# Attention layers of a graph network: products padded to 128 active rows, weight rows loaded one turn later

### Which function is being tuned?

```python
def _gatv2(x, edge_index, edge_attr, Wl, bl, Wr, br, We, att, bias_out):
    src, dst = (edge_index[0], edge_index[1])
    xl = x @ Wl + bl
    xr = x @ Wr + br
    e = edge_attr @ We
    m = xl[src] + xr[dst] + e
    m = jax.nn.leaky_relu(m, NEG_SLOPE)
    logits = m @ att
    mx = jax.ops.segment_max(logits, dst, num_segments=n)
    ex = jnp.exp(logits - mx[dst])
    den = jax.ops.segment_sum(ex, dst, num_segments=n)
    alpha = ex / (den[dst] + 1e-16)
    out = jax.ops.segment_sum(xl[src] * alpha[:, None], dst, num_segments=n)
    return out + bias_out
```

### Which lines change?

Weight rows, the edge weights' matrix, the picks and the parts of the score get 128 partitions, with zeros (or products with zeros) beyond their own 9 or 12 rows; the constant of the "far" product is spread over 128 rows; in the relation stage the last third of the table is padded from 64 to 128 rows. No product has more columns than before, and none is added. On SyncE the weight rows are loaded at lead 7 instead of 8, after the zeroing of their tile, and the wait for the loads and `records_in` move from lead 7 to lead 6.

```diff
-        own_b, far_b = sb(top, "own_b", [P, P], BF16), sb(top, "far_b", [1, P], BF16)
+        own_b, far_b = sb(top, "own_b", [P, P], BF16), sb(top, "far_b", [P, P], BF16)
...
-                nc.vector.memset(k.far_b[:, :], -BIG)
+                nc.vector.memset(k.far_b[:, :], -BIG / P)
...
+                nc.vector.memset(k.rel2[NTYPE:P, D:2 * D], 0.0)
...
-    LOAD, HERE, SENT, FREE = 8, 7, 3, 0
+    LOAD, WEIGHT, HERE, SENT, FREE = 8, 7, 6, 3, 0
...
-        weight = sb("weight", [9, S, GE], BF16)
+        weight = sb("weight", [P, S, GE], BF16)
...
-        pick, parts_t, which = sb("pick", [3 * KG, KG, P], BF16), sb("parts_t", [3 * KG, 2, P], BF16), sb("which", [16, KG])
+        pick, parts_t, which = sb("pick", [P, KG, P], BF16), sb("parts_t", [P, 2, P], BF16), sb("which", [P, KG])
...
-                    sp.dma_start(weight[:, u, :], k.wrows[:, bass.ds(e0, GE)]).then_inc(loads_in[u], 16)
+
+                def weigh_in(g, a):
+                    if isinstance(g, int) and a == 0:
+                        sp.wait_ge(k.stage["weights_zeroed"], 1)
+                    u = a % S
+                    sp.dma_start(weight[0:9, u, :], k.wrows[:, bass.ds(moved + (g + a) * GE, GE)]).then_inc(loads_in[u], 16)
...
-                skewed(sp, (FREE, free), (LOAD, load), (HERE, here), (SENT, send), counts=now, turn=S, total=NGA, exact=True)
+                skewed(sp, (FREE, free), (LOAD, load), (WEIGHT, weigh_in), (HERE, here), (SENT, send), counts=now, turn=S, total=NGA, exact=True)
...
+                nc.vector.memset(weight[:, :, :], 0.0).then_inc(k.stage["weights_zeroed"], 1)
+                nc.vector.memset(parts_t[:, :, :], 0.0)
...
-                    nc.scalar.activation(parts_t[:, b, :], parts_ps[b], ACT.Copy).then_inc(parts_taken, 1)
+                    nc.scalar.activation(parts_t[0:3 * KG, b, :], parts_ps[b], ACT.Copy).then_inc(parts_taken, 1)
...
-                    nc.tensor.matmul(spread_ps[b], k.far_b[:, :], k.ones_b[0:1, 0:1].to_broadcast([1, GE]), start=True, stop=False,
+                    nc.tensor.matmul(spread_ps[b], k.far_b[:, :], k.ones_b[:, 0:1].to_broadcast([P, GE]), start=True, stop=False,
...
-                        last = nc.tensor.matmul(near_ps[b][:, span], kind_t[0:NTYPE, h, span], k.rel2[0:NTYPE, D:2 * D],
+                        last = nc.tensor.matmul(near_ps[b][:, span], kind_t[:, h, span], k.rel2[:, D:2 * D],
```

More of the change, by code:

```diff
@@ L193, in program @@
             "exp_in", "weighed", "shrink", "prob_turned", "prob_ready",
-            "records_in", "rows_here", "rows_free", "joined", "rested", "parted", "parts_turned", "parts_taken")}
+            "records_in", "rows_here", "rows_free", "weights_zeroed", "joined", "rested", "parted", "parts_turned", "parts_taken")}
         k.rows_in = [sem(f"rows_in{u}") for u in range(U)]
@@ L1927, in gat_edges @@
         work, prob_t = (spare[:, i:i + n * GE].rearrange("p (b c) -> p b c", b=b) for i, n, b in ((0, 1, KG), (GE, 2, 2)))
-        att8, term, left, *split = (k.staging_t[0:p, i * D:(i + 1) * D] for i, p in enumerate((P, 9, 9, 9, 9, 9)))
+        att8, term, left, *split = (k.staging_t[0:p, i * D:(i + 1) * D] for i, p in enumerate((P,) * 6))
         term, split, even = term.bitcast(BF16)[:, 0:D], [t.bitcast(BF16)[:, 0:D] for t in split], sb("even", [P, 1])
         raw, line, score = sb("raw", [P, 2, KG]), sb("line", [P, 2, KG]), sb("score", [P, 2, 3, KG])
-        pick, parts_t, which = sb("pick", [3 * KG, KG, P], BF16), sb("parts_t", [3 * KG, 2, P], BF16), sb("which", [16, KG])
+        pick, parts_t, which = sb("pick", [P, KG, P], BF16), sb("parts_t", [P, 2, P], BF16), sb("which", [P, KG])
         gmax, before, bounded, factor = sb("gmax", [P, 1]), sb("before", [P, U]), sb("bounded", [P, U]), sb("factor", [P, U])
@@ L1993, in _ @@
                 link = lambda ins: k.link(dve, ins)
-                link(nc.vector.tensor_tensor(which[:, :], k.ident[0:16, 0:KG], k.ident[0:16, KG:2 * KG], ALU.add))
-                link(nc.vector.tensor_tensor(which[:, :], which[:, :], k.ident[0:16, 2 * KG:3 * KG], ALU.add))
+                nc.vector.memset(weight[:, :, :], 0.0).then_inc(k.stage["weights_zeroed"], 1)
+                nc.vector.memset(parts_t[:, :, :], 0.0)
+                link(nc.vector.tensor_tensor(which[:, :], k.ident[:, 0:KG], k.ident[:, KG:2 * KG], ALU.add))
+                link(nc.vector.tensor_tensor(which[:, :], which[:, :], k.ident[:, 2 * KG:3 * KG], ALU.add))
                 for q in range(KG):
-                    nc.vector.tensor_scalar(pick[:, q, :], k.ones_b[0:3 * KG, :], which[0:3 * KG, q:q + 1], None, ALU.mult)
-                split3(nc, link, split[0][:, :], split[1][:, :], split[2][:, :], We[0:9, :], left[:, :])
+                    nc.vector.tensor_scalar(pick[:, q, :], k.ones_b[:, :], which[:, q:q + 1], None, ALU.mult)
+                split3(nc, link, split[0][:, :], split[1][:, :], split[2][:, :], We[:, :], left[:, :])
                 nc.vector.tensor_scalar(att8[:, :], att[:, :], 0.8, None, ALU.mult)
                 nc.vector.scalar_tensor_tensor(work[:, 0, :], We[:, :], 0.2, att[:, :], ALU.mult, ALU.mult, accum_out=even[:, :])
-                link(nc.vector.tensor_tensor(which[0:9, 0:3], k.ident[0:9, 0:9:3], k.ident[0:9, 1:9:3], ALU.add))
-                link(nc.vector.tensor_tensor(which[0:9, 0:3], which[0:9, 0:3], k.ident[0:9, 2:9:3], ALU.add))
-                link(nc.vector.tensor_scalar(term[:, :], split[0][:, :], which[0:9, 0:1], None, ALU.mult))
+                link(nc.vector.tensor_tensor(which[:, 0:3], k.ident[:, 0:9:3], k.ident[:, 1:9:3], ALU.add))
+                link(nc.vector.tensor_tensor(which[:, 0:3], which[:, 0:3], k.ident[:, 2:9:3], ALU.add))
+                link(nc.vector.tensor_scalar(term[:, :], split[0][:, :], which[:, 0:1], None, ALU.mult))
                 for i in (1, 2):
-                    link(nc.vector.scalar_tensor_tensor(term[:, :], split[i][:, :], which[0:9, i:i + 1], term[:, :], ALU.mult, ALU.add))
+                    link(nc.vector.scalar_tensor_tensor(term[:, :], split[i][:, :], which[:, i:i + 1], term[:, :], ALU.mult, ALU.add))
                 link(nc.vector.memset(k.acc[:, :, :], 0.0))
```

### What did one profiled run look like?

One profiled execution on the slowest core, in us unless ns is written; L12 is line 12 of the kernel. 1 busy time (PEld: TensorE's weight loads), 2 busy tenths in 40 slices (PEclk: granted clock), 3 DMA queues, 4 the chain that ended last, 5 costly groups with the idle time before them and its releaser, 6 DMA issues. The chain is left out here.

```text
span 11302.9 us, 278737 instructions
## 1 busy us (share of the span) xinstructions
PE 9162.4 (81%) x57517; PEld 6272.7 (55%) x57518; DVE 7118.0 (63%) x29786; ACT 4067.8 (36%) x8284; POOL 6175.2 (55%) x6542
## 2 busy tenths in 40 slices
PE   3799999777777778867888888888888688888887
PEld 2344555456556667745555555555555466666665
DVE  6677777766667778753344444444445777777777
ACT  4466666511111112322222233333333444444444
POOL 5777777377777773233333333433342566666664
PEclk6555555676777779966666566666677788888888
DMA  5455555343444447611111111111110211111111
GB/s 172 121 144 147 149 150 151 107 114 109 111 114 115 116 120 231 206 35 30 31 30 30 30 30 30 31 30 30 29 31 17 51 45 44 45 45 44 45 44 44
DMA packets 1004744, 903.33 MB, mean 80 GB/s; under 512 B 689489, under 2 KB 748241, under 8 KB 1003732
## 3 DMA queue, kind: packets, MB, share of 16 engines
q0 software_dynamic: 243504, 527.67, 16.4%
q10 hardware_dynamic: 309878, 261.00, 8.2%
q1 hardware_dynamic: 450734, 109.26, 4.5%
HBM read 664.32 MB, written 248.93 MB: 81 GB/s over the span
## 5 line engine op out<-in xcount | busy, mean ns | idle before, releaser
L1984 POOL DMA_INDIRECT a_far<-attention_table,a_rows x1568 | 1480.9, 944 | 2412.4 <-DMA a_weight<-weight_rows 2021.8
L2269 POOL DMA_INDIRECT r_far<-node_table,r_rows x1568 | 1490.5, 951 | 921.9 <-DMA r_rows<-message_records 466.8
L1749 POOL DMA_INDIRECT message_records<-hs,f_pos x1564 | 1516.5, 970 | 632.2 <-issue 426.4
L1360 POOL DMA_INDIRECT near<-split_table,t_rows x1568 | 1513.1, 965 | 481.8 <-issue 476.6
L2030 DVE SCALAR_TENSOR_TENSOR a_line<-a_rows,a_even,a_far 128x4 f32 x444 | 100.2, 226 | 1604.0 <-SPq L1967 1499.6
L1873 PE MATMUL banks<-near,f_hot_t 128*128 x5292 | 536.4, 262 | 452.7 <-DVE hs L1802 447.3
L1833 ACT ACTIVATE f_hot_t<-banks 128x512 bf16<-128x512 bf16 x444 | 265.1, 597 | 1728.2 <-PE banks L1862 1670.0
L2188 PE MATMUL banks<-a_far,a_prob 128*128 x3528 | 856.7, 418 | 23.2 <-issue 18.1
L1548 PE MATMUL banks<-near,w_f 20*128 20x512 f32 x784 | 807.7, 1131 | 25.3 <-DVE list_store L1436 24.3
L1539 PE MATMUL banks<-near,t_hot 128*128 x5292 | 694.0, 304 | 164.8 <-SPq L1335 107.4
L2153 PE MATMUL banks<-near,a_hot_t 128*128 x5340 | 799.5, 275 | 20.3 <-issue 20.3
(11 more groups left out here) (456 smaller groups left out, 20285.0 us busy)
## 6 DMA issues: line engine op xcount, KB each, us to landing
list_store<-soft_groups ACTq DMA_DIRECT2D x447, 256.0 KB
soft_groups<-near ACTq DMA_DIRECT2D x392, 256.0 KB
m_rows<-message_records SPq DMA_DIRECT2D x223, 264.0 KB
m_rows<-message_records POOLq DMA_DIRECT2D x223, 264.0 KB
near<-split_table,t_rows POOLq DMA_INDIRECT x1568
a_far<-attention_table,a_rows POOLq DMA_INDIRECT x1568
r_far<-node_table,r_rows POOLq DMA_INDIRECT x1568
message_records<-hs,f_pos POOLq DMA_INDIRECT x1564
```

The lines of the kernel that those rows point to most:

```text
L1360: pool.indirect_dma_start(far[:, u * KG + q, :], None, k.table3[:, :], bass.IndirectOffsetOnAxis(ap=rows[:, u, q, C_SRC:C_SRC + 1].bitcast ...
L1749: pool.indirect_dma_start(k.mrec[:, :], bass.IndirectOffsetOnAxis(ap=pos[:, u, q:q + 1], axis=0), msg[:, u * KG + q, :], None)\
L1984: pool.indirect_dma_start(far[:, u, q, 0:D + 2], None, k.gtable[:, :], bass.IndirectOffsetOnAxis(ap=rows[:, u, q, C_SRC:C_SRC + 1].bitcast ...
L2269: pool.indirect_dma_start(far[:, u, q, 0:D], None, k.table[:, :], bass.IndirectOffsetOnAxis(ap=rows[:, u, q, M_DST - M_SRC:M_DST - M_SRC + ...
```

### What were the times without the change?

| what | value |
|---|---|
| device time, median of 3 (lowest to highest) | 11288.17 us (11270.73 to 11288.47) |
| the profiled execution: time, span | 11304.61 us, 11302.9 us |
| TensorE matmul busy over the span | 9162.4 us (81%) |
| VectorE, GpSimd, ScalarE busy | 7118.0, 6175.2, 4067.8 us |
| the attention stage (first to last edge-term product, L2154) | 4928.6 to 8709.5 us |
| edge-term products in it, 4 a pair | 1780 |

### What was predicted before the run?

TensorE was taken to bound the attention stage; clock gains against +280 us of delay left about 40 us less there, with some 20 us less in the relation stage: 11230 us, between 10900 and 11520.

### Did it help?

The edit hardly moved the run time (+0.2%).

The changed kernel takes 11315.88 us (median; 11302.83 to 11323.25) against 11295.02 us before (11270.73 to 11309.11): a ratio of 1.002, 95% interval 1.0013 to 1.0027. It is 0.2% longer, in practice the same. The profiled execution took 11313.37 us, its span 11311.8 us.

A forecast was written before the change was run, and what follows sets the result against it.

The forecast's parts named there:

- the cost of the later records: Attention stage: records_in one loop later delays an estimated 160 turns by about 1.75 us each net, +280 us.
- the few-row products hold the clock down: Attention stage: few-row products cause TensorE's low granted clock (0.68); padding should raise it at no cost.
- What the clock is worth: Attention stage, 445 turns: at full clock throughout, the stage would lose about 580 us.
- 40 us less in the attention stage: Attention stage net: partial clock gain against +280 us for later records, about 40 us less.
- full clock in 40% of 160 turns: Attention stage: clock full in about 40% of delayed turns, 70% of other ring turns, nearly all the rest.
- The 9.48 us: Attention stage: one turn, load to load, read as at 1.2 GHz; the next took 5.57 us at 2.4 GHz.
- the ring through SyncE: Attention stage: sum, free, load, meet, maximum, exponential, sum; counted in 325 of 445 turns.
- The caution that most turns end on a ring of several engines: Attention stage: the ring through SyncE shortens only where TensorE has its part, by an estimated 1.8 us.
- the later records hold up VectorE in about 160 turns: Attention stage: columns of pair t+8 wait for the sum of t+2 where the last five groups hold no window border.
- a forecast of 20: Relation stage: padding its one 64-row product saves some 20 us.
- The forecast's strongest way to the other side: Attention stage: clock does not follow rows, later records cost 280 us alone, 11570 us; slower overall had chance 0.37.

### Why the prediction failed: the later records cost as much as the clock won

**The main cause.** The change is two changes of nearly the same size. The 128 rows alone make the kernel 373 us faster (10928.43 against 11301.46 us of the kernel before beside it); passing the records on one loop later, alone, makes it 386 us slower (11687.52 us). Together they come to +13 us by these two, and 0.2% (1.0013 to 1.0027 as a ratio) were measured, 11315.88 against 11295.02 us. The forecast was 11230 us, some 60 us faster; in its sum the cost of the later records was too small.

**That the few-row products hold the clock down: right, and shown.** With the three products of the attention stage padded to 128 rows and the records passed on as before, the granted clock in the first 3,400 us of the stage rose from 0.63 to 0.80 of 2.4 GHz; with the same tiles and setup but the products over 9, 12 and 1 rows again it was 0.62, and the time 11303.9 us, that of before. TensorE was less busy at the higher clock (2278.56 us of 3,400 against 2827.01), so its busy share did not tell which clock it would get.

**What the clock is worth: about right in the sum, in part by luck.** The forecast, 280 us of delay and 40 us less in the attention stage all the same, gives the clock some 320 us. With the later records in both kernels, padding took 340 us off the stage (from 4147.1 to 3806.7 us, first to last edge-term product); without them it took 361 us off (from 3780.9 to 3419.6 us). But the parts differ: in 143 delayed turns the clock won 88 us, where the sum had some 115 (full clock in 40% of 160 turns, where it let a turn shrink by an estimated 1.8 us; granted was 0.62, that is 2.4 GHz for 23% of the time), and in the other turns 251 us, where it had some 210. The 9.48 us that the forecast read as a turn at 1.2 GHz were granted 0.68; the turn before it, at 0.50 throughout, took 9.49 us, so the number stands. The 325 turns that it counted in the ring through SyncE were 322 by `meet`'s waits in the kernel before. The caution that most turns end on a ring of several engines, and not on TensorE alone, held: even with the rows alone VectorE's `meet` (the step that takes in the gathered rows) waits for SyncE in 260 turns, 1105.7 us.

**That the later records hold up VectorE in about 160 turns: right.** VectorE's `columns` (the step that needs a pair's records) stood over 3 us for SyncE in 160 turns, with the rows padded and without. SyncE passes on a group's records only after the group six earlier is summed, where it was seven; with no window border between them that is one turn too late for `columns`, and `score_edges`, `join` and `meet` come behind.

**What that costs: this is the step that failed.** The forecast put it at 280 us, 1.75 us in each of 160 turns, read from a turn in which VectorE came from `columns` to `meet` in 1.93 us. Measured, the later records alone made the attention stage 366 us longer (3780.9 to 4147.1 us), and with the rows padded 387 us (3419.6 to 3806.7 us). Turns taken from a pair's first edge-term product to the next pair's show where:

| turns | before, mean | later records alone, mean | longer, in all |
|---|---|---|---|
| 16 delayed turns at the border of VectorE's loop | 9.84 us | 15.41 us | 89 us |
| the 127 other turns of over 10.6 us | 9.28 us | 11.38 us | 267 us |
| the other 301 turns | 8.12 us | 8.15 us | 10 us |

VectorE's loop holds eight turns and starts over between `score_edges` and `join`. There it stood twice, ahead of `join` and of `meet`, for nothing that the profile shows ("issue"). First such a turn of the kernel before, then the same turn with the later records alone; the lines are `columns`, `join`, `meet` and the next `columns`:

```profile
5104.02 0.30 DVE L2016 TENSOR_SCALAR a_rel<-a_rows,list_store 128x4 f32 x1 [0.59 <-issue]
...
5107.38 0.16 DVE L2048 TENSOR_TENSOR a_score<-a_raw,a_line 128x4 f32<-128x4 f32 x1 [2.30 <-issue]
5110.87 0.22 DVE L2030 SCALAR_TENSOR_TENSOR a_line<-a_rows,a_even,a_far 128x4 f32 x1 [3.33 <-SPq L1967]
...
5113.92 0.23 DVE L2016 TENSOR_SCALAR a_rel<-a_rows,list_store 128x4 f32 x1 [0.58 <-issue]
```

```profile
5159.17 0.23 DVE L2019 TENSOR_SCALAR a_rel<-a_rows,list_store 128x4 f32 x1 [6.93 <-SPq L1966]
...
5162.71 0.16 DVE L2051 TENSOR_TENSOR a_score<-a_raw,a_line 128x4 f32<-128x4 f32 x1 [2.48 <-issue]
5165.17 0.23 DVE L2033 SCALAR_TENSOR_TENSOR a_line<-a_rows,a_even,a_far 128x4 f32 x1 [2.30 <-issue]
...
5174.57 0.23 DVE L2019 TENSOR_SCALAR a_rel<-a_rows,list_store 128x4 f32 x1 [6.94 <-SPq L1966]
```

Before, `meet` waits for SyncE in any case, so the loop's border is nearly hidden and the turn takes 9.90 us. With the later records `columns` itself comes late, the way from it to `meet` takes 6.00 us instead of 1.93, and the turn takes 15.40 us. The plain wait was sized well: at 1.2 GHz throughout, a delayed turn took 11.34 us where it took 9.48 to 9.49, and 1.86 us in 143 turns are 266 us. The border adds an estimated 59 us to this in its 16 turns. The lower clock adds an estimated 31 us in the other 127 (the 143 turns were granted 0.60 before and 0.50 with the later records). The last 10 us are spread over the other turns. With the rows padded the same three rows of the table are 86, 271 and 30 us longer. So the attention stage of the changed kernel grew by 26 us (3780.9 to 3806.7) where the forecast had 40 us less: 86 us more of delay, against which the clock gave some 20 us more. No run moves the border of VectorE's loop; its share is read from the traces, and why VectorE stands there so long stays open.

**The relation stage** gave 13 us (2420.5 to 2407.5 us) for a forecast of 20, at a clock of 0.90 for 0.87. By the whole time of a kernel it could not be told.

The forecast's strongest way to the other side, a clock that does not follow the rows (11570 us), was not what happened: the time came out above the forecast because a term already in the sum was too small.

### What carries over to other kernels?

A change that pads operands and also moves a wait is two changes: price each alone, and where two terms of some 300 us nearly cancel, let the chance of either sign be even. In a software pipeline, find for each wait the turn whose work releases it; one loop later is free only while there is slack of a whole turn, and here the slack was gone where no window border lay within the look-ahead of groups. Price a moved wait over a whole loop body and not by one turn: a wait that every turn has can hide the border of a loop, and once another wait ends ahead of the border, the border is paid in full (15.41 us for 9.84, one turn in eight). A stall ahead of TensorE is paid a second time in the lower clock that the idler turns are granted; here that was the smaller part.

### What did the runs show of the hardware?

Products over 128 rows, most of them zero, were granted a clock of 0.80 where the same products over 9, 12 and 1 rows were granted 0.62 to 0.63. Weight load and product of the edge term (nanoseconds, lowest, median and highest), before and with the 128 rows alone:

```profile
L2154 PEld LDWEIGHTS banks<-staging_t,a_weight x1780: 105/108/113, 4928.6 to 8709.5; 9*128 x198
L2154 PE MATMUL banks<-staging_t,a_weight x1780: 237/289/295, 4928.6 to 8709.5; 9*128 9x128 bf16 x198
```

```profile
L2162 PEld LDWEIGHTS banks<-staging_t,a_weight x1780: 110/113/152, 4933.3 to 8352.8; 128*128 x198
L2162 PE MATMUL banks<-staging_t,a_weight x1780: 218/219/314, 4933.3 to 8352.9; 128*128 128x128 bf16 x198
```

In the median the product took 219 ns for 289, since it mostly ran at the higher clock, and its weight load 113 for 108 ns; the slowest of each were longer with the padding, 314 for 295 and 152 for 113 ns. So the padding is nearly, and not quite, without a cost of its own. Why rows of zeros count for the clock is not shown here; that they do, the run with the products cut back shows (0.62, and the time of before).
